# Routing three batches' tokens by expert on the chip, with the last batch left dense

## The chip, the cores and the metric

The kernel runs on one core of a Trainium2 chip. The metric is device time in microseconds (us): the median of several executions. A profiled execution gives a span, from the first to the last instruction, and a trace of each engine: TensorE (PE; its weight loads are PEld), VectorE (DVE), ScalarE (ACT), GpSimd (POOL) and SyncE (SP), which issues transfers.

## The reference

Four batches of 256 tokens with 256 channels (x), a side input f of the same shape and a condition vector per batch:

```python
x = x + attn(cond(x, f, f, w, u, time_emb), W_K, W_Q, W_V, W_O)
x = x + ffn(cond(x, f, f, w2, u2, time_emb), gate_w, expert_w, expert_b)
# cond: exp(k), exp(k)*v scanned forward and backward with a decay per channel;
#       out = sigmoid(r) * num / max(den, 1e-8) * (0.8 + 0.2 * tf)
# attn: 16 heads of 128, causal, softmax in float32, summed back to 256 channels
# ffn (8 experts, the best 2 of each token):
logits = einsum('td,ed->te', xf, gate_w)
top_w, top_i = top_k(logits, 2); top_w = softmax(top_w)
gates = zeros((T, 8)).at[arange(T)[:, None], top_i].set(top_w)
y = einsum('td,edo->eto', xf, expert_w) + expert_b[:, None, :]
out = einsum('te,eto->to', gates, y)
```

Only two of eight gates of a token are not zero, but the sum over experts can be computed over all eight.

## The kernel before

Everything is float32 in value. For a product, each operand is split into a high part (`_hi`, a reduced float32 form) and the remainder (`_lo`), and three passes are made, high x high, high x low, low x high: the helper `three` (L1093, L1094, L1095). ScalarE makes the high part with a copy, VectorE or GpSimd the low one with a subtraction.

The attention is cut into 16 blocks of (group of four heads, batch), `BLOCKS`, and each block into four heads: 64 units. For unit u TensorE does `scores(u)`, a projection of Q and K for unit u + 2, half of a V projection in the first two or so heads of a block, `values(u - 3)`, at some units half of an output projection, and `turn(u - 1)`, three transposes of probabilities (L1163). VectorE does `maxima`, the reciprocals of sums, and the low parts `qk_low`, `v_low`, `pT_low`, `z_low`; ScalarE the exponentials and high parts; GpSimd `shares` (L433, dividing by the sum), `z_last` (L439), and the low parts of weights (`refill`, L398). Each engine has its own program, ordered by hand: a list per engine gives for each side job a unit and a place in it ("M", "V", "E": middle, behind the reciprocals, end). Engines meet on semaphores, and each runs its own list strictly in order.

Weights are double buffered by group: group g uses half g % 2 of `w_hi` and `w_lo`. The eight experts' weights are "group 4" and so go into half 0, freed by group 2. Before, groups 2 and 3 each run over all batches in turn, so group 2 is done after block 11, and the experts' refills stand at units 47 to 59.

The second cond is ready as `num2` when attention ends; `tanh`, then `y2_last(b)` make the input `y2[b]` of the feed-forward once both halves of a batch's last output are added (`add_output`). `logits(b)` are eight passes of 8 columns (L1204). `gate_first` and `gate_last` on VectorE (L922 to L952) find the two best experts and their weights. `gates_turn(b)` transposes the gates, `base(b)` puts x plus the gated bias into a bank (four transposes, L1228, two passes, L1232), which ScalarE copies to `acc`. Then eight `experts(j)` for each batch: token tile t, expert pair, 3 x 2 passes of 512 columns into one of four banks `psE`, and VectorE's `add_experts(j)` (L979), two operations, multiplies each half by the token's gate and adds it to `acc`. All 32 steps of all batches are dense: each token goes through all eight experts. The first seven or so stand between the last softmax units, where TensorE would otherwise wait. SP stores each 128 tokens' result once its last expert is added (L377).

## Time and profile before

| | us |
|---|---|
| median of 3 runs | 359.32 (359.05 to 359.32) |
| profiled execution | 359.07 |
| its span | 357.2 |
| TensorE busy | 339.4 |
| VectorE busy | 308.4 |
| ScalarE busy | 251.7 |
| GpSimd busy | 223.5 |

The profiled execution's time is 1.87 us above its span: what lies around the instructions. Busy time of TensorE counts overlapping passes once; the duration in a row of a pass is longer than the distance from its start to the next start, since passes are pipelined. So costs in a full stream are read from starts.

### The profile page before, as it was taken

The numbers are of one execution on the slowest core, as the hardware profiler recorded it, in microseconds if no ns is written. First come the engines' busy times: TensorE is split into PE (matmuls) and PEld (weight loads), VectorE is DVE, ScalarE is ACT, GpSimd is POOL, SyncE is SP. The second block draws the span as 40 slices with busy tenths as digits, with TensorE's granted clock in tenths as the row PEclk, the third lists the DMA queues.
The fourth block names the chain that finished last, engine by engine and source line by source line (L and its number), as shares of the span: only waits on it lengthen the run. The fifth ranks groups of instructions, "written<-read, shape, count | busy, mean of one in ns | idle before, by whom it ended". The sixth has DMA issues, their size and how long they took to land.

```text
span 357.2 us, 7425 instructions
## 1 busy us (share of the span) xinstructions
PE 339.4 (95%) x2396; PEld 316.5 (89%) x2396; DVE 308.4 (86%) x888; ACT 251.7 (70%) x685; POOL 223.5 (63%) x237
## 2 busy tenths in 40 slices
PE   0877999999999999999999999999999999999996
PEld 0766989999999999999999999999999989888885
DVE  4987998999999899999998999898756796879865
ACT  5879887989788969887968897888857856321000
POOL 5967887865856597978957996685863635121000
PEclk9999899999999999999999999999999999999999
DMA  4570008100000000013100013100000000000000
GB/s 149 204 237 3 0 2 290 55 15 2 2 0 3 1 2 2 0 61 118 38 22 3 2 50 130 60 2 0 3 2 1 2 0 3 0 0 31 30 31 29
DMA packets 4549, 14.14 MB, mean 40 GB/s; under 512 B 776, under 2 KB 1824, under 8 KB 3872
## 3 DMA queue, kind: packets, MB, share of 16 engines
q1 hardware_dynamic: 4368, 13.67, 11.4%
q8 instruction: 20, 0.33, 0.4%
q14 instruction: 17, 0.14, 0.1%
q10 hardware_dynamic: 144, 0.01, 0.0%
HBM read 12.61 MB, written 1.05 MB: 38 GB/s over the span
## 4 chain that ended last, share of the span: by engine, by line
PE 86%; DVE 8%; ACT 3%; issue 1%; DMA 1%; POOL 0%; DVEq 0%; POOLq 0%
PE psQK L1093 10%; PE psQK L1095 10%; PE psQK L1094 10%; PE psT L1163 6%; PE psS L1093 5%; PE psO L1093 5%; PE psO L1094 4%; PE psO L1095 4%; PE psV L1093 4%; PE psZ L1179 4%; PE psV L1094 4%; PE psV L1095 4%; PE psS L1095 4%; PE psS L1094 4%; PE psS L1148 2%; PE psZ L1181 2%
## 5 line engine op out<-in xcount | busy, mean ns | idle before, releaser
L433 POOL TENSOR_SCALAR prob<-prob,rsum 128x256 f32<-128x256 f32 x60 | 59.7, 995 | 45.2 <-DVE rsum L891 44.9
L658 ACT ACTIVATE prob<-prob,ntop 128x256 f32<-128x256 f32 (+1 forms) x128 | 57.2, 449 | 33.7 <-DVE ntop L883 33.4
L1093 PE MATMUL psQK<-y_hi,w_hi 128*128 128x256 f32 x256 | 73.4, 287 | 0.9 <-DVE y_lo L813 0.9
L1095 PE MATMUL psQK<-y_hi,w_lo 128*128 128x256 f32 x256 | 72.7, 284 | 0.0
L1094 PE MATMUL psQK<-y_lo,w_hi 128*128 128x256 f32 x256 | 72.6, 284 | 0.0
L439 POOL TENSOR_TENSOR z_lo<-z_lo,z_two 128x256 fp32r<-128x256 f32 x64 | 48.9, 763 | 26.0 <-DVE z_lo L909 25.9
L398 POOL TENSOR_TENSOR w_lo<-raw,w_hi 128x512 fp32r<-128x512 f32 x40 | 52.3, 1324 | 5.5 <-ACT w_hi L519 5.4
L1093 PEld LDWEIGHTS psQK<-y_hi,w_hi 128*128 128x128 f32 x256 | 49.1, 192 | 2.7 <-POOL w_lo L398 0.8
L1094 PEld LDWEIGHTS psQK<-y_lo,w_hi 128*128 128x128 f32 x256 | 49.2, 192 | 1.1
L895 DVE TENSOR_TENSOR qk<-psQK,qk 128x512 fp32r<-128x512 f32 x64 | 43.6, 682 | 7.1 <-ACT qk L646 6.6
L1095 PEld LDWEIGHTS psQK<-y_hi,w_lo 128*128 128x128 f32 x256 | 49.1, 192 | 0.0
L646 ACT ACTIVATE qk<-psQK 128x512 fp32r<-128x512 f32 x64 | 37.4, 584 | 6.5 <-PE psQK L1095 6.0
L680 ACT ACTIVATE z_two<-psZ 128x512 fp32r<-128x512 f32 x64 | 37.7, 590 | 4.3 <-PE psZ L1182 4.3
L904 DVE TENSOR_TENSOR pT<-psT,pT 128x384 fp32r<-128x384 f32 x64 | 35.4, 553 | 4.8 <-ACT pT L673 4.5
L1093 PE MATMUL psO<-z_two,w_hi 128*128 128x256 f32 x128 | 37.6, 294 | 0.0
L1095 PE MATMUL psO<-z_two,w_lo 128*128 128x256 f32 x128 | 36.2, 283 | 0.0
L1094 PE MATMUL psO<-z_lo,w_hi 128*128 128x256 f32 x128 | 36.2, 283 | 0.0
L673 ACT ACTIVATE pT<-psT 128x384 fp32r<-128x384 f32 x64 | 30.8, 481 | 5.3 <-PE psT L1163 5.1
L1163 PE MATMUL psT<-identf,prob 128*128 128x128 f32 x192 | 32.4, 278 | 1.8 <-ACT prob L667 1.7
L665 ACT ACTIVATE prob<-prob,rsum 128x128 f32<-128x128 f32 x64 | 25.4, 397 | 4.1 <-DVE rsum L891 4.1
L1179 PE MATMUL psZ<-pT,v_hi 128*128 128x512 f32 x64 | 25.4, 397 | 2.5 <-issue 2.4
L1093 PE MATMUL psV<-w_hi,y_hi 128*128 128x512 f32 (+1 forms) x66 | 26.3, 399 | 0.5 <-DVE v_lo L899 0.5
(172 smaller groups left out, 1042.5 us busy)
## 6 DMA issues: line engine op xcount, KB each, us to landing
raw<-in_weights SPq DMA_DIRECT2D x5, 1024.0 KB, 6.4
raw<-in_weights SPq DMA_DIRECT2D x10, 512.0 KB, 4.2
out<-fT SPq DMA_DIRECT2D x8, 128.0 KB, 1.7
fT<-in_fT SPq DMA_DIRECT2D x2, 256.0 KB, 5.5
xT<-in_xT SPq DMA_DIRECT2D x2, 256.0 KB, 6.7
fT<-in_fT SPq DMA_DIRECT2D x1, 512.0 KB, 5.5
xT<-in_xT SPq DMA_DIRECT2D x1, 512.0 KB, 5.3
expert_b<-in_expert_b SPq DMA_DIRECT2D x2, 8.0 KB
```

The costliest lines, as they stand in the source:

```text
L398: pool.tensor_tensor(w_view(w_lo[:, g % 2], kind, part), w_view(raw, kind, part), w_view(w_hi[:, g % 2], kind, part).bitcast(F32), ALU.sub ...
L433: pool.tensor_scalar(prob[:, k, P:3 * P], prob[:, k, P:3 * P], rsum[:, k, 1:2], None, ALU.mult).then_inc(shared, 1)
L439: pool.tensor_tensor(z_lo[:, i % 2, h], z_lo[:, i % 2, h].bitcast(F32), z_two[:, i % 2, h, 1].bitcast(F32), ALU.add).then_inc(z_ready, 1)
L646: act.activation(qk_hi[:, u % 2], psQK[u % 2][:], ACT.Copy).then_inc(qk_hi_done, 1)
L658: ins = act.activation(prob[:, k, lo:hi], prob[:, k, lo:hi], ACT.Exp, scale=-1.0, bias=ntop[:, k, q:q + 1], accum_out=ssum[:, k, q:q + 1])
L680: act.activation(z_two[:, i % 2, h], halves(psZ), ACT.Copy).then_inc(z_hi_done, 1)
L895: dve.tensor_tensor(qk_lo[:, u % 2], psQK[u % 2][:], qk_hi[:, u % 2].bitcast(F32), ALU.subtract).then_inc(qk_ready, 1)
L1093: pe.matmul(out, ah, bh, start=first and k == 0, stop=False)
L1094: pe.matmul(out, ah, bl, start=False, stop=False)
L1095: ins = pe.matmul(out, al, bh, start=False, stop=last and k == n - 1)
L1163: ins = pe.transpose(psT[:, n * P:(n + 1) * P], prob[:, u % 2, c * P:(c + 1) * P], identf[:])
L1179: pe.matmul(psZ[:], v_hi[:, i % 2, 0, heads], pT[:, k, :, P:3 * P], start=True, stop=False)
```

## The change

Batches 0, 1 and 2 no longer go through all experts. Their 768 tokens x 2 choices are sorted by expert on the chip into 19 tiles of 128 rows (the most that rounding each expert up to whole tiles can need), each tile belonging to one expert:

1. `y2_turn(b)` transposes y2 back to token rows, ScalarE copies them into `acc` (`tokens_copy`), SP stores them to a buffer in DRAM, `tokens`.
2. `ranks` counts by matmul, for each token and expert, how many came before; `places` and `table` turn that into a row for each choice and an expert for each tile; `rows_hot`, `tokens_hot` and `token_lists` invert it: which token sits in which row.
3. GpSimd gathers each tile's 128 token rows from DRAM with an indirect transfer (`gather_tokens`), in pairs, three pairs of buffers. `sorted_turn` transposes them, `sorted_high` and `sorted_low` split them, and `sorted_experts` makes 6 passes of 256 columns per tile, the weights' columns given by registers of TensorE.
4. ScalarE copies the result, SP stores it to `sorted_rows`; when all ten pairs are stored GpSimd gathers each token's two rows back (`gather_rows`, 12 transfers), and `combine` adds them with the two gates.

Batch 3 keeps its eight dense steps, which come last on TensorE. Its blocks come last in `BLOCKS`, after all others of groups 2 and 3, so group 2's weights stay in use until block 14 and the experts' refills move to units 58 and later. The dense steps between the last softmax units are gone. The gates' weights are made from a tanh on ScalarE, their products on GpSimd. The routing transposes use the bank `psT` instead of `psV`.

```diff
-BLOCKS = [(g, b) for b in range(B) for g in (0, 1)] + [(g, b) for g in (2, 3) for b in range(B)]
+BLOCKS = [(g, b) for b in range(B) for g in (0, 1)] + [(g, b) for g in (2, 3) for b in range(B - 1)] + [(2, B - 1), (3, B - 1)]
 UNITS = GH * len(BLOCKS)
...
+    ("qk", 4, 0, 58, "M"),
+    ("qk", 4, 1, 58, "E"),
+    ("qk", 4, 2, 59, "M"),
+    ("qk", 4, 3, 59, "E"),
+    ("v", 4, 0, 60, "M"),
+    ("v", 4, 1, 61, "M"),
...
+SB = B - 1
+ST = SB * TT
+SORTED = 2 * ST
+
+SPARSE = (SORTED * P + E * (P - 1)) // P
+RING = 3
+PAIRS = (SPARSE + 1) // 2
```

On SP, behind the loads:

```diff
+        for b in range(SB):
+            sp.wait_ge(tokens_copied, b + 1)
+            sp.dma_start(tokens[b * T:(b + 1) * T, :].rearrange("(t p) c -> p t c", t=TT), acc[:, b]).then_inc(tokens_stored[b], 16)
+        for q in range(PAIRS):
+            sp.wait_ge(sorted_copied, q + 1)
+            sp.dma_start(sorted_rows[2 * q * P:(2 * q + width(q)) * P, :].rearrange("(t p) c -> p t c", p=P),
+                         sorted_y(q).rearrange("p (t c) -> p t c", c=C)).then_inc(sorted_stored, 16)
...
+        for i in range(ST):
+            sp.wait_ge(combined, 2 * (i + 1))
+            store(i)
+        for t in range(TT):
+            sp.wait_ge(expert_read, 6 + t + 1)
+            store(ST + t)
```

On GpSimd:

```diff
+        def gather_tokens(q):
+            if q == 0:
+                pool.wait_ge(listed_int, 1)
+                pool.wait_ge(y2_done, SB)
+                for b in range(SB):
+                    pool.wait_ge(tokens_stored[b], 16)
+            if q >= RING:
+                pool.wait_ge(sorted_turned, q - RING + 1)
+            for t in range(2 * q, 2 * q + width(q)):
+                pool.indirect_dma_start(out=span(sorted_x, t % (2 * RING) * C, C), out_offset=None, in_=tokens,
+                                        in_offset=bass.IndirectOffsetOnAxis(ap=token_at[:, t:t + 1], axis=0)).then_inc(sorted_in[q % RING], 16)
+
+        def gather_rows(i):
+            if i == 0:
+                pool.wait_ge(sorted_stored, 16 * PAIRS)
+                pool.wait_ge(pv_done, UNITS)
+            for k in range(2):
+                j = k * ST + i
+                pool.indirect_dma_start(out=returned(j), out_offset=None, in_=sorted_rows,
+                                        in_offset=bass.IndirectOffsetOnAxis(ap=row_int[:, j:j + 1], axis=0)).then_inc(returned_in[i], 16)
 
...
         z_last(60)
+        gate(2)
         z_last(61)
         z_last(62)
+        refill("o", 4, 0)
         z_last(63)
-        y2_low(2)
-        y2_low(3)
+        refill("o", 4, 1)
+        for q in range(4):
+            gather_tokens(q)
+        y2_low()
+        for q in range(4, 7):
+            gather_tokens(q)
+        gate(3)
+        for q in range(7, PAIRS):
+            gather_tokens(q)
+        for i in range(ST):
+            gather_rows(i)
```

On ScalarE:

```diff
+        def tokens_copy(b):
+            act.wait_ge(y2_turned, b + 1)
+            if b == 0:
+                act.wait_ge(c_dve[1], cond_base(7, COND_DVE) + COND_DVE[1])
+            act.activation(flat(acc[:, b]), psY[b][:], ACT.Copy).then_inc(tokens_copied, 1)
...
+        def sorted_high(q):
+            act.wait_ge(sorted_turned, q + 1)
+            if q >= RING:
+                act.wait_ge(sorted_done, q - RING + 1)
+            elif q == 0:
                 act.wait_ge(qk_done, UNITS)
...
+                act.wait_ge(v_done, TT * len(BLOCKS))
+            act.activation(span(sorted_hi, q % RING * 2 * C, width(q) * C), psX[q % 2][:, 0:width(q) * C], ACT.Copy).then_inc(sorted_hi_done, 1)
+
+        def sorted_copy(q):
+            act.wait_ge(sorted_done, q + 1)
+            act.activation(sorted_y(q), psE[q % 4][:, 0:width(q) * C], ACT.Copy).then_inc(sorted_copied, 1)
...
+        gate_weights(2)
         pT_high(62)
         z_high(61)
         pT_high(63)
+        refill("o", 4, 0)
         z_high(62)
+        refill("o", 4, 1)
...
+        for q in range(PAIRS):
+            if q + 2 < PAIRS:
+                sorted_high(q + 2)
+            sorted_copy(q)
```

On VectorE (`places` is eleven operations, each on a few dozen columns, each but one waiting for the last; `tokens_hot` two on 240 columns, `table` three on up to 160):

```diff
+        def places():
...
+            dve.wait_ge(placed, 1)
+            dve.tensor_reduce(tiles_of, over, AX.X, ALU.add).then_inc(placed, 1)
+            dve.wait_ge(placed, 2)
+            dve.tensor_tensor_scan(tiles_end, every[:, 0:E], tiles_of, 0.0, ALU.mult, ALU.add).then_inc(placed, 1)
+            dve.wait_ge(placed, 3)
...
+            dve.tensor_copy(row_int, row_at).then_inc(placed, 1)
+            dve.wait_ge(placed, 8)
+            dve.tensor_scalar(span(split_int, 0, SORTED), row_int, 7, None, ALU.logical_shift_right).then_inc(placed, 1)
+            dve.tensor_scalar(span(split_int, SORTED, SORTED), row_int, P - 1, None, ALU.bitwise_and).then_inc(placed, 1)
+            dve.wait_ge(placed, 10)
+            dve.tensor_copy(split, split_int).then_inc(placed, 1)
...
+        def rows_hot(lo, hi):
+            dve.wait_ge(placed, 11)
+            dve.wait_ge(c_dve[1], cond_base(7, COND_DVE) + COND_DVE[1])
+            for j in range(lo, hi):
+                dve.tensor_scalar(row_hot[:, j], row_no, split[:, SORTED + j:SORTED + j + 1], None, ALU.is_equal).then_inc(hot, 1)
+
+        def sorted_low(q):
+            dve.wait_ge(sorted_hi_done, q + 1)
+            if q == 0:
+                dve.wait_ge(qk_done, UNITS)
+                dve.wait_ge(v_done, TT * len(BLOCKS))
+            elif q >= RING:
+                dve.wait_ge(sorted_done, q - RING + 1)
+            at, n = q % RING * 2 * C, width(q) * C
+            dve.tensor_tensor(span(sorted_lo, at, n), psX[q % 2][:, 0:n], span(sorted_hi, at, n).bitcast(F32),
+                              ALU.subtract).then_inc(sorted_ready, 1)
+
+        def combine(i):
+            b, t = i // TT, i % TT
+            dve.wait_ge(base_added, b + 1)
+            dve.wait_ge(returned_in[i], 32)
+            for k in range(2):
+                if k:
+                    dve.wait_ge(combined, 2 * i + 1)
+                dve.scalar_tensor_tensor(acc[:, b, t], returned(k * ST + i), gw[:, b, k, t:t + 1], acc[:, b, t],
+                                         ALU.mult, ALU.add).then_inc(combined, 1)
...
+        rows_hot(0, 4)
+        pT_low(62)
+        rows_hot(4, 8)
+        z_low(61)
+        pT_low(63)
+        rows_hot(8, SORTED)
+        tokens_hot()
+        z_low(62)
+        add_output(14)
+        z_low(63)
+        tokens_listed()
+        gT_low(0)
+        add_output(15)
+        gT_low(1)
+        sorted_low(0)
+        sorted_low(1)
+        y2_last(3)
+        for q in range(2, PAIRS):
+            sorted_low(q)
+            if q == 4:
+                gate_first(3)
+            if q == 8:
+                gT_low(2)
+        add_experts(0)
         add_experts(1)
         add_experts(2)
+        add_experts(3)
+        combine(0)
+        combine(1)
         add_experts(4)
+        combine(2)
         add_experts(5)
+        combine(3)
         add_experts(6)
+        combine(4)
+        combine(5)
         add_experts(7)
```

On TensorE:

```diff
+        def ranks():
+            pe.wait_ge(known_set, 4)
+            pe.wait_ge(picked, 3 * SB)
+            pe.wait_ge(qk_ready, UNITS - 1)
+            pe.matmul(psR, before, picked_of, start=True, stop=False)
+            for t in range(ST):
+                ins = pe.matmul(psR[:, t + 1:ST + 1], every, picked_of[:, t:t + 1].to_broadcast([P, ST - t, E]), start=False, stop=t == ST - 1)
+            ins.then_inc(ranked, 1)
+
+        def token_lists():
+            pe.wait_ge(hot, SORTED + 1)
+            for j in range(SORTED):
+                ins = pe.matmul(psI, row_hot[:, j], token_hot[:, j], start=j == 0, stop=j == SORTED - 1)
+            ins.then_inc(listed, 1)
+
+        def sorted_turn(q):
+            pe.wait_ge(sorted_in[q % RING], sum(16 * width(n) for n in range(q % RING, q + 1, RING)))
+            if q >= 2:
+                pe.wait_ge(sorted_ready, q - 1)
+            elif q == 0:
+                pe.wait_ge(z_half, UNITS)
+            else:
+                pe.wait_ge(x_added, len(BLOCKS))
+            for n in range(width(q) * CB):
+                ins = pe.transpose(psX[q % 2][:, n * P:(n + 1) * P], span(sorted_x, q % RING * 2 * C + n * P, P), identf[:])
+            ins.then_inc(sorted_turned, 1)
+
+        def sorted_experts(q, offsets):
+            pe.wait_ge(sorted_ready, q + 1)
+            if q >= 4:
+                pe.wait_ge(sorted_copied, q - 3)
+            elif q == 0:
+                pe.wait_ge(listed_int, 1)
+                pe.wait_ge(maxed, 2 * UNITS)
+            elif q == 1:
+                pe.wait_ge(tokens_copied, SB)
+            for n in range(width(q)):
+                out, at = psE[q % 4][:, n * C:(n + 1) * C], offsets[2 * q + n]
+                for c in range(CB):
+                    high, low = (span(s, q % RING * 2 * C + n * C + c * P, P) for s in (sorted_hi, sorted_lo))
+                    w_high, w_low = (w[:, bass.ds(at + c * C, C)] for w in w_flat)
+                    pe.matmul(out, high, w_high, start=c == 0, stop=False)
+                    pe.matmul(out, low, w_high, start=False, stop=False)
+                    ins = pe.matmul(out, high, w_low, start=False, stop=c == CB - 1)
+            ins.then_inc(sorted_done, 1)
...
                 project_qk(u + 2)
             if 1 <= h <= TT and i == 0:
                 project_v(i, h - 1)
+            if u == 63:
+                ranks()
             if u >= 3:
                 values(u - 3)
             if h == 3 and i >= 1:
                 output(i - 1, 0)
-            if h == 0 and i >= 2:
+                if i == 14:
+                    output(i - 1, 1)
+            if h == 0 and i >= 2 and i != 15:
                 output(i - 2, 1)
...
+            turn(u - 1)
+            if u == 56:
+                y2_turn(0)
+            if u == 59:
+                y2_turn(1)
+            if u == 62:
+                y2_turn(2)
+
+        values(61)
+        output(14, 1)
+        turn(63)
+        values(62)
+        values(63)
+        token_lists()
         gates_turn(0)
         base(0)
         output(15, 0)
+        output(15, 1)
         gates_turn(1)
+        weights_there()
+        pe.wait_ge(tabled, 3)
...
+        sorted_turn(0)
+        sorted_turn(1)
         base(1)
...
+        for q in range(PAIRS):
+            if q + 2 < PAIRS:
+                sorted_turn(q + 2)
+            sorted_experts(q, offsets)
+            if q == 0:
+                base(2)
+            if q == 2:
+                logits(3)
+            if q == 6:
+                gates_turn(2)
+            if q == 7:
+                base(3)
+        for j in range(7):
+            experts(j)
+        experts_by_halves(7)
```

## Rows read from the trace of the kernel before

**Rows 1.** The page: busy us, share of the span, instructions.

```profile
PE 339.4 (95%) x2396; PEld 316.5 (89%) x2396; DVE 308.4 (86%) x888; ACT 251.7 (70%) x685; POOL 223.5 (63%) x237
```

**Rows 2.** Busy us of each engine in a stretch, clock, DMA share, GB/s.

```profile
core 0: us, PE busy (x) PEld busy (x) DVE busy (x) ACT busy (x) POOL busy (x), PEclk, DMA share, GB/s
40.00:240.00 200.00, 199.20 (x1507) 190.15 (x1506) 187.85 (x531) 166.25 (x462) 152.23 (x149) 1.00 0.12 38
```

**Rows 3.** The chain that ended last, share of the span by engine.

```profile
PE 86%; DVE 8%; ACT 3%; issue 1%; DMA 1%; POOL 0%; DVEq 0%; POOLq 0%
```

**Rows 4.** Timeline of the end: start us, us, engine, line, tile.

```profile
349.77 0.39 PE L1094 MATMUL psQK<-w_lo,y_hi 128*128 128x512 f32 x1
...
352.94 0.28 PE L1093 MATMUL psS<-w_hi,y_hi 128*128 128x256 f32 x1
...
354.26 0.28 PE L1095 MATMUL psV<-w_hi,y_lo 128*128 128x256 f32 x1
354.64 0.48 DVE L979 SCALAR_TENSOR_TENSOR fT<-psV,gates,fT 128x256 f32<-128x256 f32 x1
```

**Rows 5.** Timeline of TensorE in units 54 to 59.

```profile
255.56 0.36 PE L1148 MATMUL psS<-qk 128*128 128x256 f32 x1
...
256.30 0.47 PE L1093 MATMUL psV<-w_hi,y_hi 128*128 128x512 f32 x1
...
257.75 0.28 PE L1093 MATMUL psQK<-y_hi,w_hi 128*128 128x256 f32 x1
...
259.18 0.39 PE L1179 MATMUL psZ<-pT,v_hi 128*128 128x512 f32 x1
...
259.70 0.51 PE L1163 MATMUL psT<-identf,prob 128*128 128x128 f32 x3
259.97 0.36 PE L1148 MATMUL psS<-qk 128*128 128x256 f32 x1
...
284.88 0.95 PE L1204 MATMUL psT<-gate_w,tiles 128*128 128x8 f32 x8
285.69 0.52 PE L1163 MATMUL psT<-identf,prob 128*128 128x128 f32 x3
```

**Rows 6.** GpSimd's groups, 255 to 300 us: busy us, mean ns, idle.

```profile
L433 POOL TENSOR_SCALAR prob<-prob,rsum 128x256 f32<-128x256 f32 x11 | 10.2, 923 | 12.8 <-DVE rsum L891 12.7
L439 POOL TENSOR_TENSOR z_lo<-z_lo,z_two 128x256 fp32r<-128x256 f32 x10 | 7.4, 737 | 9.0 <-DVE z_lo L909 9.0
L398 POOL TENSOR_TENSOR w_lo<-raw,w_hi 128x512 fp32r<-128x512 f32 x4 | 5.6, 1406 | 0.0
```

**Rows 7.** Timeline of VectorE around the gates of batch 1.

```profile
303.93 0.56 DVE L904 TENSOR_TENSOR pT<-psT,pT 128x384 fp32r<-128x384 f32 x1 [2.00 <-ACT pT L673]
304.40 0.16 DVE L922 COPY logit<-psT 128x16 f32<-128x16 f32 x1
...
305.36 0.17 DVE L931 CAST bestf<-besti 128x16 f32<-128x16 uint32 x1
...
309.25 0.41 DVE L909 TENSOR_TENSOR z_lo<-psZ,z_two 128x256 fp32r<-128x256 f32 x1
309.58 0.16 DVE L937 TENSOR_SCALAR gden<-gexp 128x2 f32<-128x2 f32 x1
309.78 0.17 DVE L939 RECIPROCAL gw<-gden 128x2 f32<-128x2 f32 x1
```

**Rows 8.** A small GpSimd operation, 0 to 60 us.

```profile
L473 POOL TENSOR_SCALAR decay_one<-decay 128x8 f32<-128x8 f32 x1 | 0.2, 242 | 0.0
```

**Rows 9.** The output's stores, from issue to landing.

```profile
DMA to landing us min/median/max: 1.7/1.7/2.4
```

**Rows 10.** Stretches as in rows 2, where TensorE's granted clock falls.

```profile
30.00:34.00 4.00, 2.40 (x15) 1.90 (x14) 3.25 (x11) 3.66 (x12) 1.99 (x3) 1.00 0.01 4
34.00:40.00 6.00, 5.22 (x30) 5.20 (x31) 5.66 (x15) 5.97 (x17) 4.57 (x4) 0.72 0.00 0
```

**Rows 11.** A copy and a subtraction of 512 columns, 255 to 358 us.

```profile
L895 DVE TENSOR_TENSOR qk<-psQK,qk 128x512 fp32r<-128x512 f32 x9 | 6.2, 686 | 1.8 <-ACT qk L646 1.8
...
L680 ACT ACTIVATE z_two<-psZ 128x512 fp32r<-128x512 f32 x14 | 8.3, 593 | 4.3 <-PE psZ L1182 4.3
```

More of the change, by code:

```diff
@@ L240, in build, with span, flat @@
     acc = fT
+    def span(t, lo, n):
+        return t[:, lo:lo + n]
+    EK, EUK, EKV, XD, XN, GD, GN = range(7)
+    def flat(t):
+        return t.rearrange("p c n -> p (c n)")
+    gT = [w_hi[:, (GROUPS - 1) % 2, SLOT_Q, b // 2, b % 2 * T:(b % 2 + 1) * T] for b in range(B)]
+    gT_of = [w_hi[:, (GROUPS - 1) % 2, SLOT_Q, 0], gT[2], gT[3]]
+    TURNS = ((0, 1), (2,), (3,))
+    known, small_int = flat(tiles[:, 0, XD]), flat(tiles[:, 0, EKV]).bitcast(I32)
+    before, every = span(known, 0, P), span(known, P, P)
@@ new lines, in build @@
+    split_int, split = span(route, 224, 2 * SORTED).bitcast(U32), span(route, 248, 2 * SORTED)
+    over = span(route, 272, E * ST).rearrange("p (e k) -> p e k", k=ST)
+    tiles_of, tiles_end, tiles_from = span(route, 320, E), span(route, 328, E), span(route, 336, E)
+    behind = span(route, 344, (SPARSE + 1) * E).rearrange("p (t e) -> p t e", e=E)
+    row_hot = tiles[:, 1, EUK:XD + 1].rearrange("p a c n -> p (a c n)").rearrange("p (j n) -> p j n", n=P)
+    spare = flat(tiles[:, 1, XN])
+    tile_hot = span(spare, 0, SORTED * (SPARSE + 1)).rearrange("p (j t) -> p j t", t=SPARSE + 1)
@@ new lines, in build @@
+    token_hot = span(spare, 240, SORTED * (SPARSE + 1)).rearrange("p (j t) -> p j t", t=SPARSE + 1)
+    expert_no = span(spare, 480, SPARSE + 1)
+    wides = [gates_wide[:]] + [fT[:, B - 1, c].rearrange("p (t n) -> p t n", t=TT) for c in range(CB)] + [gates_wide[:]]
+    sorted_x = num2[:, 0:SB].rearrange("p b c n -> p (b c n)")
+    sorted_hi, sorted_lo = (y[:, 0:SB].rearrange("p b c n -> p (b c n)") for y in (y_hi, y_lo))
+    raw_flat = raw[:].rearrange("p s c n -> p (s c n)")
+    row_flat = tiles[:, 1, EUK:XD + 1].rearrange("p a c n -> p (a c n)")
@@ L242, in ps, with sorted_y, returned @@
+    w_flat = [w[:, GROUPS % 2].rearrange("p s c n -> p (s c n)") for w in (w_hi, w_lo)]
+    def sorted_y(q):
+        n = min(2, SPARSE - 2 * q) * C
+        return span(raw_flat, 2 * q * C, n) if q < 8 else span(row_flat, 2 * (q - 8) * C, n)
+    def returned(j):
+        v = (v_hi if j < 8 else v_lo)[:].rearrange("p a t n -> p (a t n)").bitcast(F32)
+        return span(v, j % 8 * C, C)
     def ps(name):
@@ L993, in _ @@
             at(*ADD_AT[i], add_output, i)
-        at(59, "M", y2_last, 0)
-        at(61, "V", gate_first, 0)
-        at(61, "V", gate_last, 0)
-        at(61, "E", gT_low, 0)
-        at(62, "M", y2_last, 1)
-        at(63, "V", add_experts, 0)
+        at(55, "M", y2_last, 0)
+        at(57, "V", gate_first, 0)
+        at(58, "M", y2_last, 1)
+        at(60, "V", gate_first, 1)
+        at(61, "M", y2_last, 2)
+        at(62, "V", gate_first, 2)
+        at(63, "V", places)
+        at(63, "E", table)
         def do(u, place):
@@ L1319, in _ @@
         turn(7)
-        for u in range(9, 55):
+        for u in range(9, UNITS):
             i, h = u // GH, u % GH
@@ L1352, in _ @@
-        values(54)
-        project_v(14, 0)
-        scores(58)
-        turn(56)
-        project_qk(60)
-        project_v(14, 1)
-        values(55)
-        turn(57)
-        project_qk(61)
-        scores(59)
-        values(56)
-        output(13, 0)
-        turn(58)
-        scores(60)
-        project_qk(62)
-        values(57)
-        scores(61)
-        turn(59)
-        output(13, 1)
-        project_v(15, 0)
-        project_qk(63)
-        values(58)
-        experts(0)
-        gates_turn(0)
@@ L1376, in _ @@
-        turn(60)
-        scores(62)
-        values(59)
-        project_v(15, 1)
-        scores(63)
-        turn(61)
-        experts(1)
-        base(0)
-        values(60)
-        experts(2)
-        output(14, 0)
-        turn(62)
-        output(14, 1)
-        values(61)
-        turn(63)
-        experts(3)
-        values(62)
-        experts(4)
-        experts(5)
-        values(63)
-        experts(6)
-        logits(2)
+            turn(u - 1)
+            if u == 56:
+                y2_turn(0)
```

442 lines of the change are left out of this document (221 added, 221 removed).

## The prediction

> **What bounds the kernel now.** I read the page's busy shares first [rows 1]: TensorE is busy 95% of the span, no other engine over 86%. The stretch from 40 to 240 us [rows 2] says where this holds: TensorE is idle there for 0.8 of 200 us, VectorE for 12. The chain that ended last [rows 3] is TensorE for 86% of the span. So TensorE time removed from the expert stage is worth its full length, as long as nothing else takes its place; the question is what the new stage makes TensorE wait for. The last matmul [rows 4] starts at 354.26 us and could be followed at 354.4; from there to the span's end at 357.2, the last addition (0.48) and a store, it is 2.8; from the addition's end at 355.12 it is 2.1. The profiled execution took 359.07 us, 1.87 us more than its span, 0.25 us under the median of 359.32. I sum spans and add 1.87.
>
> **TensorE's removed and added work.** An expert pass of 512 columns follows the last by 0.226 us (14 steps from 349.77 to 352.94), one of 256 columns by 0.12 us (11 steps from 352.94 to 354.26) [rows 4]. Eight 8-column passes take 0.81 us and three 128-column transposes 0.27 us, so 0.10 and 0.09 each [rows 5].
> Removed: 24 dense steps of batches 0 to 2, six passes each: 144 x 0.226 = 32.6 us.
> Added: 19 tiles x 6 passes x 0.12 = 13.7; 38 transposes of gathered rows x 0.09 = 3.4; 12 transposes of y2 = 1.1; seven passes in `ranks` 0.7; twelve in `token_lists` 1.2. Sum 20.1. Logits, base and gates' transposes stay. Net 12.5 us less; with no wait the span would be 344.7 us. That is the floor for the faster side.
>
> **Where TensorE stands before routing.** Up to unit 54 the instruction counts per unit are the same. The next unit starts at 259.97 [rows 5]. A unit costs: scores 0.74, a QK projection 1.43, values 0.52, turn 0.27, half a V projection 1.45, logits 0.81, all differences of starts in [rows 5]; half an output, twelve 256-column passes, 1.44; `y2_turn`, four transposes, 0.36. By the new order units 55 to 59 take 4.4, 5.6, 4.4, 4.4 and 7.0, so unit 60 starts near 285.8, 61 at 288.8, 62 at 294.0 and 63 at 297.4. Six of the eight expert refills move from units 47 to 54 into 58 to 62, the last two behind unit 63, since their half of the weights' buffer now serves group 2 until then. In units 58 to 62 GpSimd has 8.4 us of refills, 4.6 of shares, 3.7 of z [rows 6] and some 2 of gates, 18.7 in a stretch of 23 us; it is late by under 1 us in unit 62, which a waiting TensorE hides. Without that slack a late share would hold `turn` and with it both projections behind it.
>
> **The routing chain, on VectorE.** Before, experts filled every gap of the last softmax units; now nothing does. `gate_first(2)` runs in unit 62, nine small instructions from 304.40 to 305.53 [rows 7], plus three, 1.6 us together. It ends near 298.5, so `ranks`, ahead of `values(60)` on TensorE, waits 0.2. VectorE comes to unit 63's maxima at 299.5 and, behind the exponentials, to its reciprocal at 301.2. `places` is eleven dependent small operations; dependent ones start 0.20 apart [rows 7], the wider ones more: 2.5 us, ends 303.7. `table` 0.8; twelve `row_hot` comparisons 0.2 each, 2.4; `tokens_hot` 0.7. Between them stand `pT_low(62)`, `pT_low(63)` at 0.47 and z_low at 0.33 [rows 7]. So `z_low(61)` ends at 307.3 and `z_low(62)` at 309.6, where before they were done when asked. TensorE has finished `turn(63)` at 304.0 and waits: 3.4 us for `values(62)`, 1.8 us for `values(63)`. Then `token_lists`, 310.2 to 311.4, `token_at` at 311.7.
> GpSimd must still do z_last(63), needing z_low(63) at 311.2, and the last refill of 1.4: it is free for the first gather at 313.7. Meanwhile TensorE does the gates, `base(0)` and `output(15)`, 4.5 us with 1 us of waiting, until 316.7.
>
> **A gather.** No row shows one. Below, it costs GpSimd what its 128x8 operations cost, 0.24 us; above, a whole 128x512 pass, 1.41 us [rows 6, 8]. It handles 128 indices, one in each partition, and writes two addresses for each: I take the middle between the 0.24 and the 0.92 of a 128x256 multiply, 0.58 us. Landing: 1.7 us after issue, from the output's stores of the same 128 KB [rows 9].
> The Trainium skill ("DMA: Bandwidth & Descriptors", section on latency and other measured facts) puts the first byte of a DMA from GpSimd at about 1 us and lays it to writing descriptors, against 0.6 us from the hardware path. By that page's 1 us on the queue for each gather the estimate would be 363.6 us, slower than before; no row here shows it.
> First pair landed 313.7 + 1.2 + 1.7 = 316.6, transposed 317.1, ScalarE's copy 0.59, VectorE's subtraction 0.69 [rows 11]: tile 0 could start at 318.4. But `sorted_turn(2)` stands ahead of it on TensorE, and its pair lands at 313.7 + 6 x 0.58 + 1.7 = 318.9: the stage starts there. Loading 19 registers stands ahead of `sorted_turn(0)`; its table is ready at 305, but the loads are queued behind output(15) and the wait for the weights, so from 316.7; I give them no time of their own, since the stage starts at 318.9 anyway. Above 1 us, 0.05 a register, they would count.
>
> **The sorted stage.** 13.7 for the passes, 30 remaining transposes 2.7, two bases at 0.6 (four transposes, two passes), logits 0.81, a gates' transpose 0.2 = 18.6. Register addresses: a load and an 8-column pass together need 0.10 us, a 256-column pair takes 0.12, so two hundredths a pair are free; that bounds them at nothing below, and above at 0.05 us for one more instruction with each of the 12, 0.5 us per tile. I take 0.06 per tile, 1.2, near the lower end, since the sequencer can be ahead of the array. Sorted work ends at 318.9 + 19.8 = 338.7. GpSimd's 19 x 0.58 + 2.6 for `y2_low` and the gates is 13.6 us: under TensorE's 19.8, so it is not the bound here.
>
> **The end, two branches.** Dense: 7 x 1.365 + 1.44 = 11.0, then 2.8 as in [rows 4]: 338.7 + 13.8 = 352.5. Rows: copy and hops 0.5, store 2.0 with its issue, 12 gathers 7.0, last landing 2.0, `combine(5)` and `add_experts(7)` behind it 1.9 (four additions of 0.48 [rows 4]), store 2.1: 338.7 + 15.5 = 354.2. The rows end last, by 1.7. With 1.87 around the span: 356.1 us, the forecast. The six output stores that left before one batch at a time now stand behind three token stores and ten pair stores on SP's queue; each waits for its own `combine`, over a microsecond apart, so the queue adds nothing.
>
> **Rivals.**
> (a) GpSimd's queue is the bound. Both ends show it at once: from about 0.83 us per gather the rows' branch alone (338.7 + 8.5 + 12 x 0.83) reaches the span of before. At 1.1 us the third pair lands at 322.0 and the last gather is issued at 313.7 + 20.9 + 2.6 = 337.2; both give a sorted end near 341.8, rows in and stored 341.8 + 8.5 + 13.2 = 363.5, time 365.4. At the upper end, 1.41, it is 374. For it: GpSimd's ordinary passes are 0.7 to 1.4 us [rows 6]. Against: its small ones are not. Slower; 0.25.
> (b) Register addresses cost TensorE's queue 0.5 us per tile instead of 0.06: 8.4 more, 364.5. For it: pairs are issued with only 0.02 us spare. 0.12.
> (c) The clock. Behind 1.6 us of idle time in 30 to 34 us TensorE ran at a granted 0.72 over the next 6 us [rows 10], part of it at the lower level, 1.2 GHz. The waits for values(62) and values(63) are longer. Six microseconds of work at the lower level cost up to 3: 359.1, no change. 0.08.
> (d) The dense batch covers the rows wholly: gathers under 0.44 us, or VectorE's small steps shorter than I took. The dense branch ends it, 352.5 + 1.87 = 354.4, and with 2 us less waiting 352. 0.15.
> The forecast itself, 354.5 to 358.5 with the gather between 0.45 and 0.75: 0.40.
>
> **Numbers.** About 0.2% is what a measurement of this kernel can tell from no change, here 358.6 to 360.0. Faster: (d) 0.15 and 0.36 of the forecast's 0.40, together 0.51. Same: (c) 0.08 and 0.01 of the forecast's. Slower: (a) 0.25, (b) 0.12 and the 0.03 of the forecast's in which two terms go wrong together, 0.40. The range 351.5 to 366 leaves out (a) beyond about 1.1 us a gather and a tail almost without waits; the forecast's own is 354.5 to 358.5.
>
> **What would show it.** TensorE busy 12 us lower, idle near 7 us between 303 and 319, nearly none in the sorted stage: step right. Idle between tiles, released by a gather: (a). The pitch of 256-column passes in the sorted stage above 0.13: (b). Granted clock under 1 between 305 and 325: (c). At the end the last VectorE operations should wait for DMA landings, not for TensorE. Most likely to break it: a gather's price, then VectorE's small steps, counted from only a few rows.

## The result, and the profile after

The changed kernel takes 388.14 us (median of 4 runs, 387.07 to 389.25) against 359.19 of the kernel before beside it: ratio 1.081 (95% interval 1.078 to 1.083), 29 us slower, where I forecast 3 faster. The profiled execution took 387.07, its span 385.3: 31.1 above the span I summed, 354.2.

The page of the kernel after: TensorE's busy time, the clock it was granted in 40 slices, and the chain that ended last.

```profile
PE 338.4 (88%) x2454; PEld 319.2 (83%) x2454; DVE 299.7 (78%) x861; ACT 263.8 (68%) x712; POOL 254.9 (66%) x295
...
PEclk9999999999999999999999999999999986988995
...
PE 70%; DVE 10%; issue 7%; POOL 5%; ACT 4%; DMA 2%; POOLq 0%; DVEq 0%; ACTq 0%
```

Against [rows 1] TensorE is only 1 us less busy, and the last eight slices say why: much of its work ran at less than full clock. Against [rows 3] its share of the chain fell from 86 to 70%.

The three parts in which I had summed, on the changed kernel's trace: up to the first pass of a sorted tile 329.07 us (forecast 318.9); from there to where the last one could be followed, at 361.56 (its start plus 0.12), 32.5 (19.8); the tail from there to the span's end 23.7 (15.5). Late by 10.2, 12.7 and 8.2.

GpSimd's groups after 312 us (engine, operation, tiles, count, busy time and ns of one, idle time before them and what ended it), then the gathers' landing times:

```profile
L576 POOL DMA_INDIRECT num<-tokens,tiles x19 | 18.3, 964 | 7.8 <-issue 4.7 <-DVE tiles L1180 2.2 <-PE psZ L1508 0.8
L585 POOL DMA_INDIRECT v_hi<-sorted_rows,tiles x8 | 7.7, 968 | 13.6 <-DMA sorted_rows<-tiles 11.4 <-issue 2.1
...
num<-tokens,tiles POOLq DMA_INDIRECT x19, 3.2
```

A gather holds GpSimd for 0.96 us, with 0.30 more before the next, 1.25 from start to start, where I took 0.58; it lands 3.2 us after its issue (median; the sixth 2.7), where I took 1.7. GpSimd's timeline shows what else stands in that queue:

```profile
328.69 0.95 POOL L576 DMA_INDIRECT num<-tokens,tiles  x1 [0.30 <-issue]
332.67 1.27 POOL L527 TENSOR_TENSOR y_lo<-tiles,y_hi 128x512 fp32r<-128x512 f32 x1 [3.03 <-ACT y_hi L771]
334.09 0.96 POOL L576 DMA_INDIRECT num<-tokens,tiles  x1
...
340.35 0.95 POOL L576 DMA_INDIRECT num<-tokens,tiles  x1 [0.30 <-issue]
345.74 0.39 POOL L553 TENSOR_TENSOR gsel<-gsel,gw 128x16 f32<-128x16 f32 x2 [4.45 <-ACT gw L785]
...
346.99 1.01 POOL L576 DMA_INDIRECT num<-tokens,tiles  x1 [0.15 <-issue]
```

From the end of one gather to the start of the next it is 4.45 us around `y2_low` (L527) and 5.7 around `gate(3)` (L553). Both wait for ScalarE, which reaches their inputs only behind the copy of an earlier sorted tile; so gathers wait for tiles that wait for gathers. On TensorE's timeline the waits stand where pairs are to be transposed:

```profile
313.14 0.48 PE L1418 MATMUL psZ<-pT,v_hi 128*128 128x512 f32 x1 [1.82 <-DVE z_lo L1091]
...
313.74 4.94 PE L1466 MATMUL psQK<-tiles 128*128 128x20 f32 x24
...
321.11 1.08 PE L1492 MATMUL psT<-identf,xT 128*128 128x128 f32 x4 [1.50 <-DVE w_hi L1184]
...
338.53 1.11 PE L1508 MATMUL psZ<-identf,num 128*128 128x128 f32 x4 [3.40 <-DMA num<-tokens,tiles]
...
351.51 1.07 PE L1508 MATMUL psO<-identf,num 128*128 128x128 f32 x4 [5.03 <-DMA num<-tokens,tiles]
```

`token_lists` (L1466) is 24 passes, not 12, nearly all 0.21 apart: a product of two float32 tiles shows as two passes, and the stretch runs at half clock. The windows (length; busy time of PE, PEld, DVE, ACT, POOL; granted clock; DMA share; GB/s):

```profile
300.00:310.00 10.00, 8.35 (x64) 7.62 (x64) 9.08 (x46) 5.09 (x17) 5.08 (x10) 1.00 0.09 28
310.00:320.00 10.00, 7.24 (x36) 6.66 (x36) 4.04 (x13) 3.06 (x6) 5.44 (x6) 0.70 0.00 0
320.00:330.00 10.00, 8.61 (x58) 8.07 (x59) 3.37 (x6) 3.94 (x8) 7.03 (x8) 0.78 0.33 92
```

The clock falls to its lower level, 1.2 GHz, behind the waits for `values(62)` and `values(63)`, and again behind the later ones.

Where [rows 4] end with an addition that waits for TensorE, the changed kernel waits for a landing (first the piece of the chain, then VectorE's timeline):

```profile
378.36 2.76 DMA v_lo<-sorted_rows,tiles
```

```profile
381.21 0.48 DVE L1204 SCALAR_TENSOR_TENSOR fT<-v_hi,gw,fT 128x256 f32<-128x256 f32 x1 [1.71 <-DMA v_lo<-sorted_rows,tiles]
...
382.65 0.48 DVE L1228 SCALAR_TENSOR_TENSOR fT<-psV,gates,fT 128x256 f32<-128x256 f32 x1
```

### The profile page after: what moved, and what is told of

The parts are those of the page before. It is cut to its first block, busy times and chain, and to the rows that moved or that the text cites. A ratio compares the mean times of both kernels' runs of the same rounds, so it can differ in the third digit from the quotient of the medians.

```text
span 385.3 us, 7703 instructions
## 1 busy us (share of the span) xinstructions
PE 338.4 (88%) x2454; PEld 319.2 (83%) x2454; DVE 299.7 (78%) x861; ACT 263.8 (68%) x712; POOL 254.9 (66%) x295
## 4 chain that ended last, share of the span: by engine, by line
PE 70%; DVE 10%; issue 7%; POOL 5%; ACT 4%; DMA 2%; POOLq 0%; DVEq 0%; ACTq 0%
PE psQK L1332 7%; PE psQK L1334 7%; PE psQK L1333 7%; PE psT L1402 5%; PE psO L1332 4%; PE psO L1333 4%; PE psO L1334 4%; PE psV L1332 4%; PE psZ L1418 3%; PE psV L1333 3%; PE psV L1334 3%; PE psS L1332 2%; PE psS L1387 2%; POOL v_hi L585 2%; PE psS L1334 2%
## 5 line engine op out<-in xcount | busy, mean ns | idle before, releaser
L1091 DVE TENSOR_TENSOR z_lo<-psZ,z_two 128x256 fp32r<-128x256 f32 x64 | 26.5, 414 | 1.0 <-ACT z_two L851 1.0
```

## The experiments

Fifteen kernels, each against the kernel before on the same chip. "Start" is the first sorted pass, "stage" and "tail" are the two stretches behind it, all from the profiled execution, us. The time is the median of four executions, in e3 and e6 of two.

| | time, us | ratio (interval) | start | stage | tail |
|---|---|---|---|---|---|
| changed kernel | 388.1 | 1.081 (1.078–1.083) | 329.1 | 32.5 | 23.7 |
| e8 quarter rows | 387.7 | 1.078 (1.075–1.080) | 328.9 | 34.5 | 23.6 |
| e9 half indices | 386.9 | 1.078 (1.075–1.081) | 329.7 | 31.8 | 22.7 |
| e6 plain on GpSimd | 389.3 | 1.084 (1.081–1.087) | 330.2 | 32.8 | 23.8 |
| e1 gathers first | 380.4 | 1.059 (1.057–1.061) | 329.0 | 24.9 | 24.0 |
| e3b rows plain | 383.9 | 1.069 (1.066–1.072) | 330.0 | 33.1 | 18.1 |
| e3 first choice only | 384.5 | 1.070 (1.066–1.075) | 329.3 | 35.5 | 16.6 |
| e7 plain copies | 376.9 | 1.048 (1.046–1.050) | 329.8 | 27.4 | 18.3 |
| e14 free transfers | 369.7 | 1.029 (1.028–1.031) | 330.0 | 20.2 | 18.8 |
| e18 free and clocked | 365.0 | 1.016 (1.014–1.017) | 324.3 | 20.6 | 18.1 |
| e20 fewer additions | 361.6 | 1.006 (1.004–1.008) | 324.3 | 20.6 | 15.1 |
| e10 half lists | 386.3 | 1.074 (1.071–1.077) | 327.6 | 34.9 | 23.7 |
| e5 busy waits | 388.3 | 1.080 (1.078–1.082) | 328.5 | 35.2 | 23.9 |
| e13 together | 378.6 | 1.054 (1.052–1.057) | 329.0 | 22.2 | 24.0 |
| e17 attention first | 378.6 | 1.055 (1.053–1.058) | 327.9 | 23.4 | 24.0 |
| e19 refills between | 378.0 | 1.054 (1.050–1.057) | 327.3 | 23.6 | 24.1 |

**What a gather is made of (e8, e9, e6).**

```diff
-  pool.indirect_dma_start(out=returned(j), ..., in_=sorted_rows, ...row_int[:, j:j + 1]...)
+  e8: out=returned(j)[:, 0:C // 4], in_=sorted_rows.rearrange("r (a c) -> (r a) c", a=4)
+  e9: out=returned(j)[0:P // 2], index row_int[0:P // 2, j:j + 1]
+  (token gathers alike)
+  e6: pool.dma_start(span(sorted_x, ...), tokens[t % ST * P:(t % ST + 1) * P, :])   # tokens only
```

> Every gather fetches 64 of a row's 256 columns (the rest of each row is left out): 128 indices as before, a quarter of the bytes. Theory A (a gather costs GpSimd time for its indices or for itself, not for its bytes): the duration on GpSimd stays at 0.95 us and the time within 3 us of 388. Rival (the transfer of scattered rows is what the queue waits for): the duration falls toward 0.3 us and the time by 15 us or more.

> Every gather fetches 64 rows instead of 128 (the upper 64 partitions of each tile are left out). Theory A1 (GpSimd pays per index): a gather falls from 0.95 to about 0.5 us and the time to 372 to 380. Theory A2 (GpSimd pays per instruction, whatever it fetches): 0.95 stays and the time is within 3 us of 388.

> The 19 token gathers are plain transfers of fixed rows issued by GpSimd itself (so the wrong tokens are worked on); the 12 gathers back stay. Theory (the price lies in the indirect form): a plain one holds GpSimd for less than 0.5 us, the stage shortens by 5 us or more. Rival (any transfer that GpSimd issues costs it about a microsecond): 0.95 stays, 386 to 389 us.

GpSimd's groups, of the rows fetched with half the indices:

```profile
L585 POOL DMA_INDIRECT v_hi<-sorted_rows,tiles x8 | 7.2, 901 | 13.5 <-DMA sorted_rows<-tiles 11.3 <-issue 2.1
```

With a quarter of the bytes a token gather took 0.96 us as before; with half the indices 0.92 and a row gather 0.90 against 0.97. So nearly all of the price is one of the instruction, not of rows or bytes: A2, and A1 fell. A plain transfer from GpSimd took 0.55 us of its queue, less than half of 1.25, and yet nothing was won: the theory's shorter stage did not come, and the rival's time came for another reason than the rival's. The timeline of that run shows it:

```profile
335.06 3.21 POOL L576 DMA_DIRECT2D num<-tokens  x6
346.83 0.39 POOL L553 TENSOR_TENSOR gsel<-gsel,gw 128x16 f32<-128x16 f32 x2 [8.56 <-ACT gw L784]
...
347.86 2.70 POOL L576 DMA_DIRECT2D num<-tokens  x5
```

The six transfers take 3.2 us of the queue instead of 7.2, and GpSimd waits 8.56 us for the gates' weights instead of 4.45. In this order it is not the gather's price that sets the stage, but the two jobs that stand in its queue.

**The order in GpSimd's queue (e1).**

```diff
-        for q in range(4):
+        for q in range(PAIRS):
             gather_tokens(q)
         y2_low()
-        for q in range(4, 7):
-            gather_tokens(q)
         gate(3)
-        for q in range(7, PAIRS):
-            gather_tokens(q)
```

`gates_turn(2)`, `base(3)`, `gates_copy(2)`, `base_copy(3)` and `gT_low(2)` go behind the sorted tiles.

> GpSimd makes all 19 token gathers before y2_low and gate(3); on the other engines what waits for these two goes behind the sorted tiles. Theory A (GpSimd's queue is the bound of the sorted stage, 1.25 us from one gather to the next, and the two jobs that stand between gathers hold it 4.4 and 5.7 us longer because they wait for ScalarE): gathers run from 319.2 to about 343, the sorted tiles end near 349 instead of 361.6, and what follows them stays at 23.7: 373 to 376 us. Rival (TensorE or the buffers' ring sets the pace of the tiles, the two jobs only fill GpSimd's spare time): 385 to 388 us.

The order was worth 7.8 us of time, all of it in the stage (32.5 to 24.9). I expected some 13; the time lies between the theory's and the rival's. The gathers did end at 343.35, but the last full pair, issued at 339.9 and 341.2, landed late:

```profile
346.93 1.12 PE L1501 MATMUL psZ<-identf,num 128*128 128x128 f32 x4 [2.66 <-DMA num<-tokens,tiles]
```

Gathers issued from 341 to 344 us took 6.2 us to land instead of 3.0, and the store beside them 5.5 instead of 2.1; e17 shows a wait of 2.2 us for the same pair. What disturbs transfers there was not found.

**No gathers at all (e7, e14).** e7 has all 31 as plain transfers from SyncE; e14 also moves the stores off that queue:

```diff
+        for q in range(RING): load_tokens(q)             # SyncE, plain, fixed rows
+        for q in range(PAIRS):
+            if q + RING < PAIRS: load_tokens(q + RING)
-            sp.wait_ge(sorted_copied, q + 1); sp.dma_start(sorted_rows[...], ...)   # e7: kept; e14: to GpSimd
+        for q in range(SORTED): sp.dma_start(returned(...), sorted_rows[...])
```

> All 31 gathers are replaced by plain transfers of the same 128 KB from fixed rows, issued by SyncE at the same places and behind the same waits (the rows are those of a fixed order, so the output leaves the sorting's effect out). Theory A (the loss is the gathers' price on GpSimd's queue): the sorted tiles become TensorE's, 20 us, from about 322 to 343, the dense branch ends it near 343 + 13.8, 357 plus 1.8 around it: 356 to 361 us. Rival (the loss lies in waits, landings or the clock, whatever makes the transfers): over 372 us.

> As the run with all transfers plain, but the stores of the sorted rows leave from GpSimd's queue, so that no load on SyncE's queue stands behind a store (fixed rows in place of the sorted ones, so the output leaves the sorting's effect out). It shows what the change would be worth if a gather cost GpSimd nothing. Theory B (three sources of loss, of which the gathers are one): first sorted pass at 329, stage 20 to 22 us, tail 18.2 us of VectorE's additions, span 367 to 370, 369 to 372 us, still slower than before. Rival (the gathers are the whole loss): 356 to 361 us.

e7's 376.9 lies in the rival's range, over 372, and not in that of the theory. In its order each load stood behind a store that waited for a tile, the same fault as in GpSimd's queue, so it could not tell the two apart. With the stores elsewhere (e14) the time is 369.7, as theory B had it, and the stage 20.2 us, TensorE's own length, as the window shows:

```profile
330.00:340.00 10.00, 10.00 (x89) 10.00 (x88) 4.90 (x17) 6.86 (x16) 3.88 (x5) 1.00 0.67 216
```

So gathers, their landings and their queue cost 18.4 us (388.1 less 369.7), and the change without them is still 10.6 us slower than the kernel before beside it, 359.1.

**The tail (e3b, e3, e20).** e3b keeps the token gathers and loads the rows back plainly from SyncE; e3 leaves out half the gathers back and their additions; e20 does that on e18.

```diff
-            for k in range(2):
+            for k in range(1):      # e3, e20: gather (load) and combine of the first choice only
```

> The token gathers stay; the 12 gathers of rows back are plain transfers from fixed rows on SyncE (so the output adds the wrong rows). Theory A' (GpSimd sets the tail, but VectorE's 28 additions of 0.48 us, 13.4 us, stand close behind): the stretch from the last sorted tile to the end goes from 23.7 to the 18 us that the run with all transfers plain showed, 382 to 383 us. Rival (TensorE's dense steps are the next bound, 13.8 us, as I forecast): 378 us.

> Only the rows of each token's first expert are gathered back and added (the second choice of batches 0 to 2 is left out): six gathers and six additions fewer. Theory A': the tail is the gathers' until they are 6 x 1.25 us fewer, from 23.7 to 16.2 us, just above VectorE's 22 additions with what lies around them, 15: 380 to 381 us. Rival (the landings or the dense steps set the tail): over 384 us.

In e3b the tail fell to 18.1 and no further; the time is 1 us above what I expected; the start was 0.9 later and the stage 0.6 longer than in the changed kernel. VectorE's timeline there runs without a gap at the end:

```profile
376.19 0.48 DVE L1208 SCALAR_TENSOR_TENSOR fT<-v_hi,gw,fT 128x256 f32<-128x256 f32 x1
...
378.02 0.48 DVE L1232 SCALAR_TENSOR_TENSOR fT<-psQK,gates,fT 128x256 f32<-128x256 f32 x1
378.54 0.48 DVE L1232 SCALAR_TENSOR_TENSOR fT<-psV,gates,fT 128x256 f32<-128x256 f32 x1
```

TensorE's last pass was at 373.94 and the last load landed at 374.25, so the end is VectorE's 28 additions: 364.74 to 379.02, with 1.7 us before and 2.2 behind. e3's tail is 16.6 (16.2 expected); its stage was 3 us longer than the changed kernel's, with the same instructions, so its time, 384.5, lies where the rival had it, though the tail does not. Eight kernels with the stage's order unchanged show 31.8 to 35.5. In the four above 34 (e8, e10, e5, e3) 34 or 35 passes of a tile start 0.19 to 0.24 us behind the last, the pace of half clock; in the other four 22 to 26 do. Ten more such passes are about 1 us of the 2 to 3; where the rest comes from is not shown.

**TensorE's own front (e10, e5, e18, e20).**

```diff
 e10: row_hot, token_hot = ....bitcast(F16)                # 12 passes instead of 24
 e5:      turn(63)
+         pe.wait_ge(tokens_copied, SB); warm(12)          # small passes with identf, into psQK[1]
          values(62)
+         warm(8)
          values(63)
 e18 = e14 with both, and:
          sorted_experts(q, offsets)
+         if q == 0: base(2); sorted_turn(2)               # behind the first tiles, not ahead
          # weights_there() moves from ahead of the register loads to just ahead of sorted_experts(0)
```

> The one-hot tables of token_lists are float16 (all their numbers are whole and under 1024), so the 12 products take 12 passes instead of the 24 that float32 showed. Theory: each of the 24 passes took 0.20 us in a stretch at half clock; 12 fewer bring the first gather and the end 2.4 us forward, 385.7 us. Rival: the first gather is held by GpSimd's refill and the stores of tokens, which end just before; under 1 us gained.

> Twenty small passes fill TensorE's waits ahead of values(62) and values(63), nothing else changes. Theory (the waits bring the granted clock to half, and token_lists pays for it): its 24 passes come 0.10 us apart instead of 0.20, the first gather 2.4 us sooner, 385.7 us. Rival (what the clock does here hides behind VectorE and GpSimd): within 1 us of 388.

> The version with free transfers, plus float16 lists, filled waits of TensorE (for the clock), and the third pair's transposes behind the first tiles' products (fixed rows in place of the sorted ones, as there). Theory B1 (in that version the start of the stage is TensorE's own chain: 24 list passes and part of output(15) at half clock): the first sorted pass comes at 324 to 326 instead of 330, everything behind it as before: 364 to 366 us. Rival B2 (the start hangs on VectorE's and GpSimd's routing chain): under 1.5 us gained, 368 or more.

> The same without the rows of the second choice of batches 0 to 2 (left out: six loads, six of VectorE's 28 additions of the tail). Theory (with free transfers the tail is VectorE's additions): 2.9 us less than the run with all rows. Rival (it is TensorE's 11 us of dense steps and the last store): under 1 us less.

e10 gained 1.8 us (2.4 expected): the lists took 0.5 us instead of 4.9, with passes 0.03 apart ahead of the fall of the clock, and GpSimd's last refill then held the first gather at 317.7. e5 restored the clock, 0.99 in 310 to 320 us instead of 0.70, and its lists took 2.8 us. TensorE's timeline of e5:

```profile
309.76 2.84 PE L1513 MATMUL psQK<-identf 128*128 128x128 f32 x24
312.36 0.48 PE L1418 MATMUL psZ<-pT,v_hi 128*128 128x512 f32 x1
...
312.97 2.00 PE L1513 MATMUL psQK<-identf 128*128 128x128 f32 x16
314.72 0.48 PE L1418 MATMUL psZ<-pT,v_hi 128*128 128x512 f32 x1
...
315.34 2.80 PE L1466 MATMUL psQK<-tiles 128*128 128x20 f32 x24
```

The filling passes took longer than the waits that they filled, 0.6 and 1.8 us, since each float32 product is two passes here too: `values(62)` began 1.8 us later than in the changed kernel and the lists 1.6 later. So the first gather came only 0.4 sooner. In 320 to 340 us the granted clock was 0.84 again, and nothing was left at the end. e5 thus shows that this filling gains nothing, and not what full clock would give. With free transfers the same two edits and the third one gave 4.7 us, within what I expected: there the start was TensorE's own chain. Which of the edits gave how much was not run. The granted clock of that run in 40 slices:

```profile
PEclk9999999999999999999999999999999999999997
```

e20's 3.4 us less for six additions of 0.48 (2.9 expected; its tail is 3.0 shorter) bear out that VectorE sets the tail there.

**Real versions with the gathers first (e13, e17, e19).** e13 is e1 with the half-size lists, the filled waits, and `add_experts(7)` ahead of `combine(4)`. e17 has no filling, and:

```diff
 VectorE:  rows_hot(0, 4) ... z_low(61) ... rows_hot(4..12), tokens_hot(), z_low(62)
+          z_low(61), z_low(62) and the pT_low between them moved ahead of most comparisons
 TensorE:  token_lists()
+          output(15, 0); output(15, 1)
           gates_turn(0); base(0)
-          output(15, 0); output(15, 1)
 GpSimd:   z_last(62)
+          z_last(63)
           refill("o", 4, 0); refill("o", 4, 1)
```

> Together: all token gathers ahead of the two other jobs, float16 lists, TensorE's waits filled, and add_experts(7) ahead of combine(4) and combine(5). Theory: 380.4 less 2.4 (lists at the pace they had), 0 to 1.2 for the clock in what is left of them, 1.0 for the two additions that no longer stand behind the last rows: 376 to 377 us. Rival: the ring of three pairs and slow landings take back what starts sooner: over 379.

> The version with the gathers first, float16 lists and the additions' new order, without the filling passes, and with the attention's last steps ahead of the routing's: VectorE makes z_low and pT_low of units 61 to 63 between fewer comparisons, output(15) stands ahead of the gates' transposes and base(0), and z_last(63) ahead of the two last refills. Theory: the waits for VectorE ahead of values(62) and values(63) shrink, output(15) ends about 319 instead of 326, the first gather starts at 316 to 317.5 and the sorted tiles 2 to 4 us sooner; the gathers still set the stage and the tail: 374 to 377 us. Rival: the lists are late by as much as the attention is early: 378 or more.

> The version with attention first, in which GpSimd begins the gathers before its last two weight refills and does these where it waits for the ring; the third pair's transposes stand behind the first tiles' products. Real gathers, full output. Theory: first gather near 315.3 instead of 318.1, the ring's wait filled, last row gather 2 to 3 us sooner: 375.5 to 376.5 us. Rival (the ring of three pairs takes it back, since TensorE waits for the refilled weights): 378 or more.

e19 is e17 with three pairs of gathers ahead of the two refills, and `sorted_turn(2)` and `weights_there()` placed as in e18:

```profile
315.55 1.20 POOL L577 DMA_INDIRECT num<-tokens,tiles  x1 [0.20 <-issue]
...
323.04 2.49 POOL L476 TENSOR_TENSOR w_lo<-raw,w_hi 128x512 fp32r<-128x512 f32 x2
325.81 0.96 POOL L577 DMA_INDIRECT num<-tokens,tiles  x1 [0.27 <-PE psZ L1505]
...
340.96 0.95 POOL L577 DMA_INDIRECT num<-tokens,tiles  x1 [0.30 <-issue]
...
353.77 1.01 POOL L586 DMA_INDIRECT v_hi<-sorted_rows,tiles  x1 [9.52 <-DMA sorted_rows<-tiles]
```

The first gather came 2.5 us sooner than in e17, but the seventh needs a buffer that TensorE empties near 325: it and all behind it came 0.3 sooner. All three versions end at 378 to 379, each about 1.5 us above the upper end of what I expected of it. e13 lies between its theory and its rival; e17 and e19 lie at their rivals' 378. In e17 the lists waited 1.39 us for VectorE's tables, which its new order had put later: the rival's mechanism. What they share is GpSimd's chain: in e19 it is 315.55, plus 38.7 for 31 gathers at 1.25, plus 2.5 at the seventh, plus 11.6 between the two groups (the last landing, its tiles, a store), plus 5.9 behind the last one (landing, additions, store): 374.3 of the span's 375.0. None of these versions beats the kernel before.

## Why the prediction was wrong, step by step

- **TensorE's work: nearly right.** In e18, at a mean clock of 0.99, TensorE is busy 333.0 us, 4.4 of them my filling passes: 10.8 less than before, where I had 12.5. Register addresses cost nothing: 256-column passes of a tile stand 0.12 apart in all versions; rival (b) is out. The 19 register loads show as 1.25 to 1.45 us ahead of `sorted_turn(0)` in e17 and e19, 0.07 each, and are hidden elsewhere.
- **Up to unit 63: 3.5 us too early.** Unit 60 began at 287.18 (285.8 forecast), 61 at 290.59, 62 at 296.77 (294.0), 63 at 300.86 (297.4). TensorE is idle 3.2 us of the 54 from 250 to 304, before 0.1 (windows): 1.0 for the logits' copy, 0.8 for `y2_last`, 1.2 with no releaser that the profile shows, 0.2 for a copy of ScalarE. In the kernel before, TensorE's units 55 to 63 stood in an order of their own, made by hand, with dense steps among them from 290.8 us on; the changed kernel runs them in the plain order. That this opened the gaps was not run by itself. I wrote that nothing fills the gaps now, and priced only 0.2 us of it.
- **The routing chain.** VectorE's steps were sized about right, and TensorE's waits from 306 to 313 us summed to 3.7 (5.2 forecast). `token_lists` was the miss, 4.9 us against 1.2: twice the passes, at half clock. `ranks` too was 14 passes, not seven, 1.6 us against 0.7. The first gather came at 319.20, forecast 313.7.
- **From the first gather to the first tile: 9.9 us, forecast 5.2.** Six gathers at 1.25 instead of 0.58 are 4.0 of the difference, the sixth's landing 1.0. Beside it stood TensorE itself at the same time, with `output(15)`, its first nine passes at half clock, until 326.1; e14, with no gather, starts no sooner (330.0), e18 at 324.3.
- **The sorted stage: the step that failed most.** I wrote that 13.6 us of GpSimd were under TensorE's 19.8 and that it was "not the bound here". That sum treats a queue as a bag of work. 19 gathers are 23.8 us, but cheaper ones alone gave nothing (e6); order gave 7.8 us (e1); and with neither the gathers nor jobs between them, the stage was 20.2 against the 19.8 that I had summed (e14).
- **The tail, 23.7 against 15.5.** Twelve gathers at 1.25 instead of 0.58 are 8.0 of the 8.2. Below them stands a bound that I left out of my dense branch: VectorE's 28 additions, 18.1 us with their surroundings against the 13.8 I gave it.
- **Rivals.** (a) came closest: with 1.1 us a gather it gave 365.4, and at the measured 1.25 its sum gives about 370. Its mechanism, the sum of GpSimd's work, was too mild: it had neither the serialized waits nor the late front. (c) happened, clock 0.70 and 0.78 from 310 to 330 us and below 1 again in the stage. What it cost by itself is not shown: e5 lost in filling what it won. (d) was out of reach: with free transfers VectorE's 28 additions held the tail at 18.1 to 18.8 us, not 13.8.
- **The gather's price.** My middle for the gather came from the wrong kin: [rows 8] are arithmetic on 8 columns, while an indirect transfer holds GpSimd for 0.96 us, about what its 128x256 pass takes (0.92, [rows 6]), and 0.30 more. The Trainium skill ("DMA: Bandwidth & Descriptors", section on latency and other measured facts) puts the first byte from GpSimd's path at about 1 us. That is a latency, which I used as time on the queue. The 0.96 us that a gather is held lies near it, but is another quantity; in the trace the gather that starts at 364.43, with none ahead of it, moves its first bytes at 366.1, 1.6 us later, so for this indirect form the measured latency is longer than the Trainium skill's. The estimate that I gave by it, 363.6, has the right sign and is still 24.5 us short.

Added up from the forecast's dense branch: 352.5, the front as in e18 (324.3 less 318.9) 5.4, the stage 0.8, the tail 4.3: 363.0, the span of e18. What is above it in the changed kernel, 22.3, is the gathers (price, landing, and the jobs between them) and the front's part that e18's edits removed together: 24 list passes, the waits at half clock, and the third pair's transposes ahead of the first tiles.

## What to carry to other kernels

Moving work to transfers that an engine issues in order puts that engine's whole queue on the path: price each instruction, and look for every job between them that waits for what they feed. When work is removed from the bound engine, list what stood ready to fill its gaps, and sum the next engine over each stretch (the 28 additions). Run the changed dataflow with its expensive transfers replaced by free ones: here that one run, 10 us slower than before with nothing gathered, settled that no tuning of the gathers alone would save the change.

## What the runs showed of the hardware

- An indirect gather of 128 rows of 1 KB takes GpSimd 0.96 us and 1.25 from start to start; 0.96 with 256 bytes a row, 0.92 with 64 rows. It lands 2.8 to 3.2 us after issue (2.5 to 2.9 with a quarter of the bytes; medians of the profile's groups). A plain 128 KB transfer from GpSimd takes 0.55 us of its queue (e6); one from SyncE lands in 2.1 to 3.0 (e7, e14).
- A product of two float32 tiles with 20 columns is two passes, in float16 one: 24 against 12. The float32 ones start 0.21 us apart at half clock (4.9 us in all) and 0.11 at full (2.8, e5), the float16 ones 0.03 at full clock (0.5, e10).
- A column address from a register costs TensorE nothing between passes (0.12 us apart, as with fixed ones in [rows 4]); loading it costs 0.07 us where nothing hides it.
- Behind idle stretches of 1.2, 0.6 and 1.8 us between 306 and 313 us TensorE's passes came at half pace, 256-column ones 0.213 apart instead of 0.12, until 324. With small passes in the second and third of these stretches the granted clock of 310 to 320 us was 0.99 instead of 0.70 (e5).
